# Expert up-projections as Strassen products: seven block products of sums in place of eight

**Profiler page.** The page is one execution under the profiler, slowest core; times in us unless marked ns, Lnnn a source line. Parts: engine busy times, 40 slices in busy tenths (PEclk is TensorE's granted clock), DMA queues, the critical chain, the costliest instruction groups (busy, mean ns, idle before and its releaser), DMA issues.

```text
span 2113.2 us, 29798 instructions
## 1 busy us (share of the span) xinstructions
PE 2068.2 (98%) x10087; PEld 1711.4 (81%) x10087; DVE 1226.7 (58%) x2685; ACT 833.9 (39%) x1353; POOL 646.0 (31%) x579
## 2 busy tenths in 40 slices
PE   5999999999999999999799999999999999999998
PEld 3888888888888888888688888888888888888887
DVE  7787877788888888887442333423324334243341
ACT  3556665555555555555331321313313223132230
POOL 2145555555555555555101102011030110201202
PEclk8999999999999999999899999999999999999999
DMA  4457544688888888887723224222142221323301
GB/s 146 143 184 248 203 163 128 208 274 270 269 269 270 266 267 268 270 270 236 212 80 100 90 68 140 82 94 94 55 135 98 89 94 57 126 88 97 109 6 60
DMA packets 177197, 334.15 MB, mean 158 GB/s; under 512 B 26480, under 2 KB 61300, under 8 KB 177079
## 3 DMA queue, kind: packets, MB, share of 16 engines
q1 hardware_dynamic: 140428, 231.03, 34.3%
q0 software_dynamic: 33600, 99.92, 14.3%
q10 hardware_dynamic: 3051, 1.73, 0.3%
HBM read 224.20 MB, written 119.05 MB: 162 GB/s over the span
## 4 chain that ended last, share of the span: by engine, by line
PE 51%; DMA 0%; DVE 0%; ACT 0%; issue 0%; POOL 0%; DVEq 0%; POOLq 0%
PE ps_g L1307 6%; PE ps_y L1307 6%; PE ps_y L1309 6%; PE ps_g L1308 6%; PE ps_g L1309 6%; PE ps_y L1308 5%; PE ps_a L1309 5%; PE ps_a L1308 5%; PE ps_a L1307 5%; PE e_ps_t L1301 1%; DMA tok<-tokens_dram 0%; ACT t_hi L1377 0%; DVE t_lo L1420 0%; POOL out_x L1266 0%; DVE new L1469 0%
## 5 line engine op out<-in xcount | busy, mean ns | idle before, releaser
L593 PE MATMUL ps_o<-w_hi,xt_hi 128*128 128x512 f32 x1024 | 423.9, 414 | 0.0
L595 PE MATMUL ps_o<-w_hi,xt_lo 128*128 128x512 f32 x1024 | 403.9, 394 | 0.0
L594 PE MATMUL ps_o<-w_lo,xt_hi 128*128 128x512 f32 x1024 | 401.4, 392 | 0.0
L1266 POOL DMA_INDIRECT out_x<-new,this_ids x64 | 68.4, 1068 | 873.2 <-DVE new L1469 873.2
L731 ACT ACTIVATE xt_hi<-ps_t 128x512 fp32r<-128x512 f32 x256 | 151.9, 593 | 359.4 <-PE ps_t L567 359.4
L1458 DVE TENSOR_TENSOR prod<-ps_a,silu 128x512 f32<-128x512 f32 x128 | 88.5, 692 | 301.8 <-PE ps_a L1309 279.9
L894 DVE SCALAR_TENSOR_TENSOR x<-ps_o,gate,x_in 128x512 f32<-128x512 f32 x256 | 191.8, 749 | 117.0 <-PE ps_o L595 87.6
L595 PEld LDWEIGHTS ps_o<-w_hi,xt_lo 128*128 128x128 f32 x1024 | 192.8, 188 | 43.4
L1400 ACT ACTIVATE h_hi<-prod 128x512 fp32r<-128x512 f32 x128 | 80.9, 632 | 370.1 <-DVE prod L1458 370.1
L593 PEld LDWEIGHTS ps_o<-w_hi,xt_hi 128*128 128x128 f32 x1024 | 193.6, 189 | 35.3
L526 POOL DMA_INDIRECT rows<-pool_dram,plug_rows x188 | 204.8, 1089 | 56.4 <-issue 51.1
(11 more groups left out here) (137 smaller groups left out, 3663.3 us busy)
## 6 DMA issues: line engine op xcount, KB each, us to landing
x_in<-in_x SPq DMA_DIRECT2D x64, 1024.0 KB
out_x<-x SPq DMA_DIRECT2D x63, 1024.0 KB, 5.2
c_in<-in_ctx SPq DMA_DIRECT2D x64, 308.0 KB
tok<-tokens_dram SPq DMA_DIRECT2D x64, 256.0 KB, 2.8
o_raw<-in_W_out SPq DMA_DIRECT2D x64, 256.0 KB, 4.5
weights<-in_W SPq DMA_DIRECT2D x16, 512.0 KB, 3.7
weights<-in_V SPq DMA_DIRECT2D x16, 512.0 KB, 5.4
wv_raw<-in_W SPq DMA_DIRECT2D x16, 512.0 KB
```

What stands on the lines that cost most here:

```text
L593: eng.matmul(ps_o[j][:], xt_hi[j][:, own], w_hi[:, c, :], start=c == 0, stop=False)
L594: eng.matmul(ps_o[j][:], xt_hi[j][:, own], w_lo[:, c, :], start=False, stop=False)
L595: mm = eng.matmul(ps_o[j][:], xt_lo[j][:, own], w_hi[:, c, :], start=False, stop=last and c == KC - 1)
```

**Old kernel.**

| quantity | value |
|---|---|
| median of 3 runs (lowest, highest) | 2114.0 us (2113.76, 2114.81) |
| profiled execution, its span | 2114.98 us, 2113.2 us |
| busy over the span: TensorE, VectorE, ScalarE, GpSimd | 98%, 58%, 39%, 31% |
| busy in 1300 to 1400 us, of 100 us: TensorE, VectorE, ScalarE, GpSimd | 100.00, 39.66, 31.11, 7.79 us |
| granted TensorE clock over the span | 0.99 of full speed |

**Task.**

```python
x = x + tanh(g_xattn[0]) * xattn(layernorm(x), ctx, ...)
x = x + tanh(g_ffn[0]) * ffn(layernorm(x), ...)
# ffn: 8 experts, top 2, capacity 1024, width 512, hidden 1024
for e in range(N_EXPERTS):
    tok, slot = nonzero(top_ids == e, size=CAPACITY, fill_value=(N, 0))
    w = probs_pad[tok, slot][:, None]
    xin = x_pad[tok]                     # 1024 x 512
    a = xin @ W[e]                       # 512 x 1024
    b = xin @ V[e]
    y = a * (b * sigmoid(b)) @ W_out[e]  # 1024 x 512
    out = out.at[tok].add(y * w)
```

**Patch.** The 512 x 1024 weights of an expert are taken in four quarters of 256 hidden columns. For W and for V, the product of a quarter with the 1024 tokens is one "unit": a 2 x 2 by 2 x 2 block product, with blocks of 256 (width) x 128 (hidden) for the weights and of 256 x 512 (tokens) for the transposed tokens. A unit is computed with seven block products (Winograd's variant of Strassen): weight sums S1 to S4, token sums T1 to T4, seven products of 6 matmuls each, and five sums behind them.

GpSimd makes the weight sums, ScalarE and VectorE split them, ScalarE copies the first product out of PSUM, and VectorE makes the five sums behind the products. W's and V's units take turns, on four PSUM banks each. Tokens are transposed in pairs of tiles; VectorE makes their sums. For the first expert the tiles of all four pairs are transposed and split ahead of the first product, and their sums ahead of the second. The remainder of W_out (`lo_out`) moves from VectorE to GpSimd. `h` is kept as float32, and its hi and lo parts are made per token tile during W_out's product, double-buffered, for `ORDER` = tiles 4 to 7, 0 to 3. Tile results are added in place in `acc` (three buffers instead of four, and no `new`). Raw W_out and token tiles have one and two buffers instead of four. The core of the diff:

```diff
+S1, S2, S3, S4, A11, A12, A22 = range(7)
+B11, B21, B22, T1, T2, T3, T4 = range(7)
+PRODUCTS = (
+    (0, A11, B11, True), (1, S2, T2, True), (2, S1, T1, True), (3, S3, T3, True),
+    (2, S4, B22, False), (0, A12, B21, False), (3, A22, T4, False),
+)
+DONE = {"p1": 1, "p6": 2, "p5": 3, "p7": 4, "p3": 5, "p2": 6, "p4": 7}
+SUMS = {"u2": 1, "u4": 2, "c22": 3, "c12": 4, "c21": 5}
+PARTS = {"c22": 1, "c12": 2, "c11": 3, "c21": 4}
...
+        t_hi = sb("t_hi", [P, 7, QC, HALF], F32R)
+        work = sb("work", [P, 4, QC, P])
+        a_sum = sb("a_sum", [P, 4, QC, P])
+        a_hi = [sb(f"a_hi{m}", [P, 7, QC, P], F32R) for m in range(2)]
+        raised = [sb(f"raised{i}", [P, HALF]) for i in range(2)]
+        banks = [[ps(f"bank{m}{i}", [P, HALF]) for i in range(4)] for m in range(2)]
...
-        h_hi = sb("h_hi", [P, HC, CAPACITY], F32R)
-        t_hi = sb("t_hi", [P, KC, CAPACITY], F32R)
-        wv_hi = [sb(f"wv_hi{i}", [P, 2, KC, P], F32R) for i in range(2)]
-        ps_g = [ps(f"ps_g{i}", [P, HALF]) for i in range(2)]
-        ps_a = [ps(f"ps_a{i}", [P, HALF]) for i in range(2)]
-        ps_t = [ps(f"e_ps_t{i}", [P, D]) for i in range(2)]
...
+                def sum_weights(unit, n_loaded, q, m):
+                    raw = wv_raw[q % 2][:, RAW_OF[m]]
+                    a11, a12 = raw[:, 0:QC, 0:P], raw[:, QC:, 0:P]
+                    a21, a22 = raw[:, 0:QC, P:], raw[:, QC:, P:]
+                    eng.wait_ge(wv_loaded[q % 2], 2 * DMA * n_loaded)
+                    wait_count(eng, a_hi_ready, SPLITS * (unit - 1) + 1)
+                    wait_count(eng, a_lo_ready, SPLITS * (unit - 1) + 1)
+                    eng.tensor_tensor(a_sum[:, S1], a21, a22, ALU.add).then_inc(a_summed, 1)
+                    eng.tensor_tensor(a_sum[:, S3], a11, a21, ALU.subtract).then_inc(a_summed, 1)
+                    eng.wait_ge(a_summed, 4 * unit + 1)
+                    eng.tensor_tensor(a_sum[:, S2], a_sum[:, S1], a11, ALU.subtract).then_inc(a_summed, 1)
+                    eng.wait_ge(a_summed, 4 * unit + 3)
+                    eng.tensor_tensor(a_sum[:, S4], a12, a_sum[:, S2], ALU.subtract).then_inc(a_summed, 1)
...
-                def raise_half(out, m, i, half):
-                    cols = slice(half * HALF, (half + 1) * HALF)
-                    for c in range(KC):
-                        mm = product(out, (wv_hi[i][:, m, c, :], wv_lo[i][:, m, c, :]),
-                                     (t_hi[:, c, cols], t_lo[:, c, cols]), c, c == 0, c == KC - 1)
-                    return mm
...
+                def multiply(m, which):
+                    bank, a, b, fresh = PRODUCTS[which]
+                    for c in range(QC):
+                        mm = product(banks[m][bank][:], (a_hi[m][:, a, c, :], a_lo[m][:, a, c, :]),
+                                     (t_hi[:, b, c, :], t_lo[:, b, c, :]), fresh and c == 0, c == QC - 1)
+                    mm.then_inc(multiplied, 1)
+                def raise_unit(e, q, m):
+                    n = QUARTERS * e + q
+                    unit = UNITS * e + 2 * q + m
+                    first = q == 0 and m == V_UNIT
+                    eng.wait_ge(a_hi_ready, SPLITS * (unit + 1))
+                    eng.wait_ge(a_lo_ready, SPLITS * (unit + 1))
+                    if first:
+                        eng.wait_ge(t_hi_ready, 2 * PAIRS * (e + 1))
+                        eng.wait_ge(t_lo_ready, 2 * PAIRS * (e + 1))
+                    if m == V_UNIT:
+                        wait_count(eng, silu_ready, len(PARTS) * (n - 1) + PARTS["c11"])
+                    else:
+                        wait_count(eng, h_ready, len(PARTS) * (n - 1) + PARTS["c11"])
+                    multiply(m, 0)
+                    if first:
+                        eng.wait_ge(t_sum_hi_ready, PAIRS * (e + 1))
+                        eng.wait_ge(t_sum_lo_ready, PAIRS * (e + 1))
+                        wait_count(eng, new_ready, ET * e)
+                    wait_count(eng, combined, len(SUMS) * (unit - 1))
+                    multiply(m, 1)
+                    multiply(m, 2)
+                    multiply(m, 3)
+                    eng.wait_ge(combined, len(SUMS) * unit + SUMS["u4"])
+                    multiply(m, 4)
+                    eng.wait_ge(p1_ready, unit + 1)
+                    multiply(m, 5)
+                    eng.wait_ge(combined, len(SUMS) * unit + SUMS["c22"])
+                    multiply(m, 6)
...
+                    for q in range(QUARTERS):
+                        for m in range(2):
+                            raise_unit(e, q, m)
...
+                def split_sums(unit, m):
+                    eng.wait_ge(a_summed, 4 * (unit + 1))
+                    wait_count(eng, multiplied, len(PRODUCTS) * (unit - 1))
+                    eng.activation(a_hi[m][:, S1:S4 + 1].rearrange("p s c h -> p (s c h)"), a_sum[:].rearrange("p s c h -> p (s c h)"),
+                                   ACT.Copy).then_inc(a_hi_ready, 1)
+                def split_blocks(unit, n_loaded, q, m):
+                    raw = wv_raw[q % 2][:, RAW_OF[m]]
+                    eng.wait_ge(wv_loaded[q % 2], 2 * DMA * n_loaded)
+                    eng.activation(a_hi[m][:, A11:A12 + 1].rearrange("p s c h -> p (s c) h"), raw[:, :, 0:P],
+                                   ACT.Copy).then_inc(a_hi_ready, 1)
+                    eng.activation(a_hi[m][:, A22], raw[:, QC:, P:], ACT.Copy).then_inc(a_hi_ready, 1)
+                def copy_p1(unit, m, first=None):
+                    eng.wait_ge(multiplied, len(PRODUCTS) * unit + DONE["p1"])
+                    wait_count(eng, combined, len(SUMS) * (unit - 1) + SUMS["u2"])
+                    if first is not None:
+                        eng.wait_ge(t_sum_lo_ready, first)
+                    eng.activation(p1, banks[m][0][:], ACT.Copy).then_inc(p1_ready, 1)
+                def gate(e, q, unit, part):
+                    own = h_part(q, part)
+                    if part == "c11":
+                        eng.wait_ge(multiplied, len(PRODUCTS) * unit + DONE["p2"])
+                        if q == 0:
+                            wait_count(eng, h_lo_ready, 2 * ET * e)
+                        source = banks[V_UNIT][0][:]
+                    else:
+                        eng.wait_ge(combined, len(SUMS) * unit + SUMS[part])
+                        source = own
+                    eng.activation(own, source, ACT.Silu).then_inc(silu_ready, 1)
...
+                def split_tokens(e, p):
+                    eng.wait_ge(turned, PAIRS * e + p + 1)
+                    if p == 0:
+                        wait_count(eng, multiplied, len(PRODUCTS) * UNITS * e)
+                    x, y = pair_banks(e, p)
+                    if later(e):
+                        eng.wait_ge(t_sum_lo_ready, PAIRS * e + p)
+                        if p == 0:
+                            eng.wait_ge(combined, len(SUMS) * UNITS * e)
+                    eng.activation(pair_sum(e, p, T3), chunks(x)[:, 0:QC], ACT.Copy).then_inc(x1_copied, 1)
+                    cols = slice(p * P, (p + 1) * P)
+                    eng.activation(t_hi[:, B11:B21 + 1, :, cols].rearrange("p s c n -> p (s c) n"), chunks(x), ACT.Copy).then_inc(t_hi_ready, 1)
+                    eng.activation(t_hi[:, B22, :, cols], chunks(y)[:, QC:], ACT.Copy).then_inc(t_hi_ready, 1)
+                def split_token_sums(e, p):
+                    eng.wait_ge(t_summed, 4 * (PAIRS * e + p + 1))
+                    eng.activation(sums_of(t_hi, p), pair_sums(e, p), ACT.Copy).then_inc(t_sum_hi_ready, 1)
...
+                split_sums(0, V_UNIT)
+                split_blocks(0, 1, 0, V_UNIT)
+                for p in range(PAIRS):
+                    split_tokens(0, p)
+                    split_token_sums(0, p)
...
+                    for q in range(QUARTERS):
+                        unit = UNITS * e + 2 * q
+                        split_sums(unit + 1, W_UNIT)
+                        copy_p1(unit, V_UNIT, PAIRS * (e + 1) if q == 0 and later(e) else None)
+                        split_blocks(unit + 1, 2 * e + q // 2 + 1, q, W_UNIT)
+                        split_out(e, QC * q)
+                        for part in ("c22", "c12", "c11", "c21"):
+                            gate(e, q, unit, part)
+                        ends = last and q == QUARTERS - 1
+                        if not ends:
+                            split_sums(unit + 2, V_UNIT)
+                        copy_p1(unit + 1, W_UNIT)
+                        if not ends:
+                            split_blocks(unit + 2, 2 * e + (q + 1) // 2 + 1, (q + 1) % QUARTERS, V_UNIT)
+                        split_out(e, QC * q + 1)
...
+                def combine(unit, m, name, out, bank, other, product, needs):
+                    eng.wait_ge(multiplied, len(PRODUCTS) * unit + DONE[product])
+                    if needs:
+                        eng.wait_ge(combined, len(SUMS) * unit + SUMS[needs])
```

(276 more changed lines are left out.)

216 lines of the change are left out of this document (90 added, 126 removed).

**Predicted.** TensorE was taken to bound the experts: 2114 - 87 (matmuls) + 24 (waits of W's fifth product) + 4 (passage to W_out) + 11 (start) = 2066 us, stated as 2062 for partly hidden waits, range 2042 to 2084.

**Effect.** Run time went down by 2.3%.

The kernel after takes 2064.55 us (2063.78 to 2064.9) against 2114.06 us before in the same comparison: a ratio of 0.9765, 95% interval [0.9748, 0.9782], 49.5 us less.

A forecast was written before the change was run, and what follows sets the result against it.

The forecast's parts named there:

- 384 matmuls fewer: TensorE, W and V products: 48 fewer matmuls in each of 8 experts at 0.2267 us, 87 us off.
- the fifth of a unit's seven products waits: TensorE, W's units: waits 0.6 to 0.9 us for VectorE's second sum, thirty-two times, 19 to 29 us added.
- the passage from W's last product to W_out's first: TensorE, end of each expert's W and V products: about 0.5 us added per expert, 4 us in all.
- the late first product of the first expert: Start of the experts: first product must wait for all four pairs of tiles and their sums, 11 us added.
- GpSimd's dependent sums paced a unit at 11.0 us: GpSimd's weight sums: unit 11.0 instead of 9.5 us, 96 us given back, 2134 us with the start; slower 0.03.
- the 4 us taken off for hidden waits: Final step of the forecast: waits may be partly hidden, so 2062 us stated instead of the summed 2066.

**Why the prediction was right, and where a step missed.**

The main cause: TensorE set the time of the experts before and still does, and the change takes 48 of 576 matmuls off each expert. With the eighth block product put back into the kernel after, and nothing else undone, it took 2127.4 us; with seven it takes 2064.55, with the old form 2114.06. So dropping the product is worth 62.8 us in this form: 87.0 us of matmuls, less 24.2 us of waits that an eighth product would cover. All the rest of the change together costs 13.3.

- Said: 384 matmuls fewer at 0.2267 us, 87 us. The count and the distance hold: 10087 to 9703 matmuls, and 0.2267 us between starts wherever TensorE doesn't wait and its clock is full. Of it 36.9 us were given back: 11.4 by the late first product, 3.7 in the first expert, 21.9 in the other seven, and 0.1 was gained at the end.
- Said: the fifth of a unit's seven products waits 0.6 to 0.9 us in each of W's 32 units, 19 to 29 us, since ScalarE's last Silu of V's unit holds the split of the next weight sums into their hi and lo parts and, through it, VectorE. The place and the cause were right: with only that Silu moved behind the split, the kernel took 2049.9 us, 14.6 less, and TensorE's waits for that sum went. The size missed: the wait is 0.41 us, and 0.11 more until matmuls run at their distance again, 32 x 0.52 = 17 us. The times that the prediction lists for this chain (0.9, 0.60, 1.05, 1.23 and twice 0.69 us) add to 5.16 us after the start of W's unit, without the smaller split between the two sums. That split took 0.92 us beside GpSimd, which makes 6.08, 0.6 us beyond the 5.4 at which TensorE gets there. But in the unit shown the chain ended at 1334.71, 5.81 us after the unit's start at 1328.90. Listed durations were added end to end, and on VectorE the next operation starts 0.08 to 0.09 us before the listed end (1331.44 + 1.23 = 1332.67, next start 1332.58), on ScalarE 0.09. With GpSimd held back until that split was done, the split took 0.68 and the wait fell to 0.17 us.
- Said: 0.5 us per expert for the passage from W's last product to W_out's first. Seen: 0.55 us (1.34 us from the first transpose to W_out's first matmul, 0.79 where nothing waits).
- Said: 11 us, without a row for the amount, for the late first product of the first expert, for which the tokens and their sums must be ready. The first product came 11.4 us later. In the first unit the fifth product waited another 2.6 us, and TensorE's clock fell back, neither of which the sum held; the kernel before had a slow start of its own inside its first expert (93.17 us against 87.40 for later ones), so the first expert still gained 7.2 us.
- Said: slower only if GpSimd's dependent sums paced a unit at 11.0 us. They took 0.72 to 1.25 us each, not 1.64. After 1070 us GpSimd had stood idle for 3.8 to 5.8 us ahead of 45 of its 59 units, and no wait of TensorE was for one of its sums, so that never came near.

So the sum of 2066 us and the stated 2062 lie on either side of the measured 2064.55. That both came so close is in part luck: the wait, set too high by 2 to 12 us, was offset by waits and slow restarts in V's units and in the first unit that the sum did not hold, and no row stood behind the 11 us of the start or the 4 us taken off for hidden waits.

**What to carry to other kernels.**

When an algorithm takes work off the engine that sets the time, look for what its own order puts in front of the next instruction of that engine: here one operation, placed one step too early in ScalarE's queue, cost 14.6 of the 37 us given back. An in-order engine that serves two engines should first do what the bounding engine waits for through others, and last what nobody needs soon. A product put back in alone tells what the removed one is worth in the new form, and how much of that the waits take: here 62.8 of 87 us were kept.

**What the runs showed of the hardware.**

VectorE's 128x512 operations with both inputs in SBUF were slowed by GpSimd's operations on tensors at the same time, those with an input in PSUM were not. In after the 93 multiplications of two SBUF tiles from 1070 us on took 1020 ns on average: 692 ns in the 33 without such an operation of GpSimd beside them, 1200 on average and up to 1835 in the 60 with one. The 93 sums from a PSUM bank into `raised` took 680 on average, hardly different with or without (682 and 676). GpSimd lost too: a 128x256 sum took 0.73 to 0.75 us alone and up to 1.25 beside such an operation of VectorE. The Trainium skill states this in "SBUF — State Buffer", section "Who interferes with whom": a VectorE instruction with two SBUF inputs contends with a GpSimd instruction that reads SBUF, one with at most one SBUF input, outside the two-port performance modes, does not. The trace agrees, with 1020 against 680 ns.

TensorE's clock at the start of the experts in after (stretch, us of it, busy us with counts of TensorE, its weight loads, VectorE, ScalarE and GpSimd, then granted clock, DMA share, GB/s):

```profile
1040.00:1044.00 4.00, 3.50 (x8) 2.65 (x9) 3.83 (x8) 0.52 (x1) 3.40 (x3) 0.50 0.00 0
1044.00:1048.00 4.00, 3.91 (x17) 2.82 (x16) 3.09 (x5) 2.07 (x4) 1.82 (x3) 0.99 0.00 0
1048.00:1050.00 2.00, 0.00 (x0) 0.00 (x0) 2.00 (x4) 1.98 (x3) 1.58 (x2) 1.00 0.00 0
1050.00:1054.00 4.00, 3.65 (x10) 2.90 (x11) 1.91 (x4) 1.15 (x3) 3.32 (x5) 0.61 0.52 173
```

After 11.7 us without work matmuls ran at half the clock (0.50, 1.2 GHz), then at the full 2.4 GHz (0.99); an idle time of 2.4 us then was followed by half the clock a second time (0.61 on average over 4 us). So this wait early in the stage was paid for twice: eight matmuls behind it came 0.2 us late each.
